# Score products of two steps issued together, in two row groups of TensorE

## The chip, the cores and the metric

The kernel runs on one core of one Trainium2 chip. The metric is the device time of one execution in microseconds (us). Before the change it is 1093.41 us, the median of 3 runs (1091.19 to 1095.31).

## The reference, cut to what matters

Two layers work on x of 16 sequences of 128 tokens and 256 features: an attention and an FFN, twice. The change lies in the attention of the second layer:

```
x = x + L0_xattn(layernorm(x), ctx)
x = x + L0_ffn(layernorm(x))
x = x + L1_xattn(layernorm(x), ctx)        # this one
x = x + L1_ffn(layernorm(x))

def L1_xattn(q, latent_kv, Wq, Wkv, Wout):  # 16 heads of 16 features
    qh = heads(q @ Wq.T);  kh, vh = heads(latent_kv @ Wkv.T)
    scores = einsum('bhqd,bhkd->bhqk', qh, kh) / sqrt(16)
    scores = where(causal, scores, finfo.min)
    return (softmax(scores) @ vh, heads joined) @ Wout.T
```

A score product of one head is 128 queries by 128 keys, with a contraction over 16 features only.

## The kernel before, in words

Everything is float32. Each engine has its own program, written out by hand; the engines keep step by semaphores, and each runs its own instructions strictly in order. The second attention is a software pipeline of 64 steps (16 sequences, 4 steps each), run by every engine as `body3`, one call for each iteration: iteration i does each part for the step that lies that part's lag behind it (`S3, T3, O3, R3, U3, Y3 = 4, 6, 8, 9, 10, 11`).

One step is four heads of one sequence. The queries and keys of step k sit in a band of 32 partitions, w = k mod 4, so that the contraction uses 32 rows of TensorE, and its row group is that of the band. The four 128x128 score blocks of a step fill one PSUM bank, and it is bank w. A float32 product shows in the trace as two matmul records, so the four products of a step are eight records.

What TensorE does in one iteration, in this order:

- `project` (L726 and the three-product helper L452 to L454): queries and keys of the next two sequences, in iterations 0, 1 and 2 of every 8; bank 6.
- `scores3`: one identity matmul of 512 columns that writes the causal mask into the bank (L742), and the four score products on top of it (L748).
- `turn_weights` (L803, L809): in the first 11 iterations alone, transposes of the FFN's weights through bank 7; the next one waits until ScalarE and VectorE have both read the one before.
- `mix3` (L776): probabilities times values of the step four behind the scores. For the first step of a sequence (iterations 0 and 4 of 8) it waits until ScalarE has copied bank 5, which holds the sequence before (`m3_out`).
- `turn_back` (L790): in iterations 0 and 4 of 8.
- `transpose3` (L761): transposes of the probabilities of the step two behind the scores, all through bank 4; each waits until VectorE has copied bank 4 of the one before (`t3_out`).
- `project_out`: L819 in iterations 1 and 5, L826 in iterations 2 and 6.

VectorE does in one iteration: `row_max3` (L1484, waits for `s3_mm`), `weights_lo` (L1530, L1532, first 11 iterations), `normalise3` (L1505, L1508), `probs_out3` (L1495, the copy of bank 4), `add3` (L1522), and a quarter of `quantise_x` (L1549 to L1565: layernorm and fp8 scales of the finished sequence). ScalarE does `project` (L919), `exps3` (four exponentials, L1112, wait for the row maximum), `mixed_out` (L919 to `late`, the copy of bank 5, in iterations 3 and 7), `weights_hi` and `ctx_out3` (L919 to `arena`, iterations 1 and 5).

Before the change `scores3` runs in every iteration and waits for the exponentials that have read its bank, four steps back. `scores` of the first attention (L539) is a second place that matters below: it makes four float32 products of 64 rows by 128 columns and alternates between rows 0 to 63 with one bank and rows 64 to 127 with another.

Of the kernel before, what the change touches and what calls it, by code (L numbers as in the profile page):

```python
# [29 lines left out]
P = 128  # L30
# [31 lines left out]
def build(nc, a, out):  # L62
    with ExitStack() as ctx:
        def sb(name, shape, dt=F32):
            return ctx.enter_context(nc.sbuf_tensor(name, shape, dt))

        def sem(name):
            return ctx.enter_context(nc.semaphore(name))
# [8 lines left out]
        identb = sb("identb", [P, P], BF16)  # L77
        mask = sb("mask", [P, 4, P], BF16)
# [52 lines left out]
        def carve(region, at, parts, shape, dt=F32):  # L131
            n = int(np.prod(shape))
            if dt == BF16:
                v = region[0:parts, at:at + (n + 1) // 2].bitcast(BF16)
                v = v[:, 0:n]
            else:
                v = region[0:parts, at:at + n]
            names = "abcd"[:len(shape)]
            if len(shape) > 1:
                v = v.rearrange(f"p ({' '.join(names)}) -> p {' '.join(names)}",  # L140
                                **{k: s for k, s in zip(names[1:], shape[1:])})
            return v
# [49 lines left out]
        q3 = carve(raw, 8448, P, [2, 2, DC, GT])  # L192
        k3 = carve(raw, 10496, P, [2, DC, GT])
# [34 lines left out]
        def bank(i):  # L228
            return ps[:, i, :]

        def bank16(i):
# [39 lines left out]
        s3_mm, s3_max, s3_exp, t3_mm, t3_out = (sem("s3_mm"), sem("s3_max"), sem("s3_exp"), sem("t3_mm"),  # L271
                                                sem("t3_out"))
# [20 lines left out]
        def wait(eng, s, v):  # L293

            if isinstance(v, int) and v <= 0:
                return
            eng.wait_ge(s, v)
# [21 lines left out]
        def stage(g, i, lag, steps, groups=NG):  # L319

            if isinstance(g, int):
                f = g * steps + i - lag
                if f < 0 or f >= groups * steps:
                    return None
                return f // steps, f % steps
            back = -((i - lag) // steps)
            return g - back, (i - lag) % steps
# [16 lines left out]

        STEPS3, NG3 = 16, 4
        S3, T3, O3, R3, U3, Y3 = 4, 6, 8, 9, 10, 11


        W_TURNS = 2 * DC * 2 + NF // 2
# [96 lines left out]
        def _(pe):  # L446
            mm = nc.tensor.matmul
# [9 lines left out]
            for n, (kind, m) in enumerate(PREP):  # L457
# [4 lines left out]
                if kind == "x":  # L462
                    pe.wait_ge(xn_ready, GB * (m + 1))
                    for k in range(GB):
                        for c in range(DC):
                            last = nc.tensor.transpose(to[:, c, k * P:(k + 1) * P],
                                                       xn_all[:, (GB * m + k) % (NB // 2), c * P:(c + 1) * P],
                                                       ident[:])
                elif kind == "wc":
                    pe.wait_ge(ld_w if m < H0 // 2 else ld_wb, 32)  # L470
                    for c in range(DC):
                        last = mm(to[:, c, :], r_wq[:, m, c * P:(c + 1) * P], r_wkcq[:, m, :])
                elif kind == "qk":
                    pe.wait_ge(ld_w2, 16 * len(WEIGHTS2))
                    for k in range(4):
                        h = 8 * (m // 2) + m % 2 + 2 * k
                        r = slice(64 * (h % 2), 64 * (h % 2) + 64)
                        for half in range(2):
                            last = mm(to[:, k, half, :], r_wqrT[r, h // 2, half * HALF:(half + 1) * HALF],
                                      r_wkrT[r, h // 2, :])  # L480
                elif kind == "vo":
                    for k in range(2):
                        for odd in range(2):
                            h = 4 * m + 2 * k + odd
                            last = mm(to[64 * odd:64 * odd + 64, k, :], r_wkckv[:, h, :], r_woT[:, h, :])
                else:
                    pe.wait_ge(kv_ready, 2)
                    for k in range(4):
                        last = nc.tensor.transpose(to[:, k * P:(k + 1) * P],
                                                   kvd[:, 4 * m + k].rearrange("p a d -> p (a d)"), ident[:])  # L490
# [241 lines left out]

            def scores3(g, i):
                s = stage(g, i, S3, STEPS3, NG3)
                if s is None:
                    return
                grp, k = s
                f, half, b, w = STEPS3 * grp + k, 2 * grp + k // 8, k // 4 % 2, k % 4
                if k % 8 == 0:
                    pe.wait_ge(pj_out, 3 * half + 3)  # L740
                wait(pe, s3_exp, f - 3)
                mm(bank(w), identb[:], mask[:].rearrange("p k l -> p (k l)"), start=True, stop=False)  # L742
                r = slice(32 * w, 32 * w + 32)
                t = slice(b * P, (b + 1) * P)
                for ct in range(DC):
                    for e in range(2):
                        o = 2 * ct + e
                        last = mm(bank(w)[:, o * P:(o + 1) * P], q3[r, k // 8, e, ct, t], k3[r, k // 8, ct, t],  # L748
                                  start=False, stop=(o == 3))
                last.then_inc(s3_mm, 1)  # L750

            def transpose3(g, i):
                s = stage(g, i, T3, STEPS3, NG3)
# [76 lines left out]
            def body3(g, i):  # L830
                project(g, i)
                scores3(g, i)
                turn_weights(g, i)
                mix3(g, i)
                turn_back(g, i)
                transpose3(g, i)
                project_out(g, i)
# [1058 lines left out]
```

## Time and profile before

| | |
|---|---|
| median of 3 runs | 1093.41 us (1091.19 to 1095.31) |
| profiled execution: span | 1091.5 us |
| profiled execution: mean granted TensorE clock | 0.943 of full |
| TensorE matmul busy | 1006.2 us, 92% |
| VectorE busy | 712.1 us, 65% |
| ScalarE busy | 453.7 us, 42% |
| GpSimd busy | 395.2 us, 36% |
| second attention (first mask to the transposes behind the last scores) | 761.4 to 976.4 us |

The times of the runs are measured apart from the profile; the profiled execution gives only its span, from its first to its last instruction, which lies 1.9 us under the median and inside the range of the runs. In the rows below a clock of 1.00 is 2.4 GHz and 0.50 is 1.2 GHz. A row of a timeline gives the start, the time until the last of the merged records ended, the engine, the line, the operation, and in brackets how long the engine sat idle before it and what ended that. Records overlap in their ends, so the time that a group really occupies TensorE is read from its start to the start of the next group.

### The profile page before, as it was taken

Reading aid. Unit: us, or ns where it says so; the run is one execution under the profiler, and the core shown is the slowest. Engines: PE = TensorE matmul, PEld = TensorE weight load, DVE = VectorE, ACT = ScalarE, POOL = GpSimd, SP = SyncE. Lnnn points to the kernel's source line nnn. Section 1 sums busy time; section 2 is a strip of 40 time slices with the busy share of each in tenths; the row PEclk is TensorE's granted clock in tenths of the full one; section 3 lists DMA queues with packets and bytes.
Section 4 is the critical chain, followed back from the end, with each engine's and each line's share of the span. In section 5 each row is a group of like instructions: output and inputs, shape, how many; then the busy total and the mean of one; then the engine's idle time right before and its main releaser. Section 6 shows DMA issues by size and latency. Waiting matters only on the chain.

```text
span 1091.5 us, 21391 instructions
## 1 busy us (share of the span) xinstructions
PE 1006.2 (92%) x7492; PEld 840.4 (77%) x7492; DVE 712.1 (65%) x1438; ACT 453.7 (42%) x1365; POOL 395.2 (36%) x446
## 2 busy tenths in 40 slices
PE   3999999999999999977878999987999999987997
PEld 3888888888888888866767888875777777765885
DVE  5577676767676767647996334342357777787984
ACT  2544343434343434344413443433334544443552
POOL 3165454545454545427734342530000000101331
PEclk9999999999999999997888999996579999998997
DMA  9210000000000000002020000000000000000000
GB/s 376 90 81 2 1 1 0 0 0 0 0 0 0 0 0 0 0 1 70 13 53 1 1 0 0 0 0 1 1 1 2 1 0 0 0 1 1 20 19 39
DMA packets 5384, 21.14 MB, mean 19 GB/s; under 512 B 1848, under 2 KB 2112, under 8 KB 4384
## 3 DMA queue, kind: packets, MB, share of 16 engines
q1 hardware_dynamic: 4224, 18.51, 4.5%
q0 software_dynamic: 544, 1.44, 0.5%
q10 hardware_dynamic: 576, 0.66, 0.2%
q8 instruction: 24, 0.39, 0.2%
q14 instruction: 16, 0.13, 0.0%
HBM read 18.51 MB, written 2.10 MB: 19 GB/s over the span
## 4 chain that ended last, share of the span: by engine, by line
PE 60%; issue 16%; DVE 12%; POOL 5%; ACT 4%; DMA 1%; ACTq 0%; POOLq 0%; DVEq 0%
PE ps L452 7%; PE ps L748 6%; PE ps L454 5%; PE ps L453 5%; PE ps L587 5%; POOL hT_lo L1767 4%; PE ps L522 4%; PE ps L539 3%; PE ps L761 3%; PE ps L568 2%; PE ps L776 2%; DVE arena L1258 2%; PE ps L553 2%; PE ps L826 1%; PE ps L742 1%
## 5 line engine op out<-in xcount | busy, mean ns | idle before, releaser
L1686 POOL TENSOR_TENSOR arena<-arena 96x256 f32<-96x256 f32 x256 | 208.9, 835 | 214.7 <-DVE arena L1258 214.6
L943 ACT ACTIVATE arena<-ps,arena 128x128 f32<-128x128 f32 x256 | 90.4, 365 | 198.6 <-DVE arena L1268 190.8
L1257 DVE TENSOR_TENSOR arena<-ps,rope_c 96x512 f32<-96x512 f32 x128 | 87.8, 686 | 128.3 <-PE ps L454 128.2
L452 PE MATMUL ps<-xn_lo,wc_hi 128*96 (+1 forms) x512 | 154.1, 301 | 1.0 <-ACTq L316 0.9
L919 ACT ACTIVATE arena<-ps 128x256 f32<-128x256 f32 (+2 forms) x260 | 110.0, 479 | 106.1 <-PE ps L553 44.7
L454 PE MATMUL ps<-xn_hi,wc_hi 128*96 (+1 forms) x512 | 143.4, 280 | 0.0
L453 PE MATMUL ps<-xn_hi,wc_lo 128*96 (+1 forms) x512 | 143.0, 279 | 0.0
L1767 POOL TENSOR_TENSOR hT_lo<-arena,hT_hi 128x512 fp32r<-128x512 f32 x64 | 83.7, 1330 | 111.4 <-ACT hT_hi L1054 111.3
L1112 ACT ACTIVATE late<-ps,arena 128x128 f32<-128x128 f32 x256 | 73.0, 368 | 103.9 <-DVE arena L1484 103.9
L452 PEld LDWEIGHTS ps<-xn_lo,wc_hi 128*96 128x96 f32 x512 | 82.3, 161 | 29.0 <-issue 18.5
L1384 DVE SCALAR_TENSOR_TENSOR x<-ps,arena,x 128x256 f32 (+1 forms) x128 | 53.1, 477 | 73.1 <-PE ps L454 73.0
L1053 ACT ACTIVATE arena<-ps,arena 128x512 f32<-128x512 f32 x64 | 44.0, 688 | 119.2 <-PE ps L454 118.2
L1258 DVE TENSOR_TENSOR arena<-ps,rope_s 96x512 f32<-96x512 f32 x128 | 86.6, 677 | 0.0
L452 PE MATMUL ps<-fc_lo,hT_hi 128*128 128x256 f32 x256 | 74.6, 291 | 10.6 <-POOL hT_lo L1767 8.5
L748 PEld LDWEIGHTS ps<-arena 32*128 32x128 f32 x512 | 67.0, 200 | 21.8 <-issue 21.8
L453 PEld LDWEIGHTS ps<-xn_hi,wc_lo 128*96 128x96 f32 x512 | 82.7, 162 | 0.4
L454 PEld LDWEIGHTS ps<-xn_hi,wc_hi 128*96 128x96 f32 x512 | 82.8, 162 | 0.0
L748 PE MATMUL ps<-arena 32*128 32x128 f32 x512 | 79.9, 299 | 0.0
L1282 DVE TENSOR_TENSOR arena<-arena 128x512 f32<-128x512 f32 x64 | 77.5, 1210 | 2.2
L454 PE MATMUL ps<-fc_hi,hT_hi 128*128 128x256 f32 x256 | 73.8, 288 | 0.0
L453 PE MATMUL ps<-fc_hi,hT_lo 128*128 128x256 f32 x256 | 73.8, 288 | 0.0
L522 PE MATMUL ps<-arena,wqk 96*64 96x256 f32 x512 | 69.4, 386 | 0.0
(206 smaller groups left out, 2244.1 us busy)
## 6 DMA issues: line engine op xcount, KB each, us to landing
arena<-in_L_ffn_fc_w SPq DMA_DIRECT2D x2, 2048.0 KB, 9.9
x<-in_x SPq DMA_DIRECT2D x2, 1024.0 KB, 7.5
arena<-in_L_xattn_Wq SPq DMA_DIRECT2D x2, 1024.0 KB, 12.5
arena<-in_L_xattn_Wo SPq DMA_DIRECT2D x1, 2048.0 KB, 22.9
out_x<-x SPq DMA_DIRECT2D x4, 512.0 KB, 2.6
arena<-in_L_xattn_w_kc_q SPq DMA_DIRECT2D x2, 768.0 KB, 14.0
arena<-in_L_xattn_W_qr SPq DMA_DIRECT2D x1, 768.0 KB, 17.0
arena<-in_L_ffn_w_down SPq DMA_DIRECT2D x1, 704.0 KB, 4.0
```

What stands on the lines that cost most here:

```text
L452: mm(o, w_hi, m_lo, start=start, stop=False)
L453: mm(o, w_lo, m_hi, start=False, stop=False)
L454: return mm(o, w_hi, m_hi, start=False, stop=stop)
L522: last = mm(bank(BB)[64 * h:64 * h + 64, 0:GT], wqk[:, 2 * p + h, half, :], roped[:, p % 2, h, half * GT:(half + 1) * GT], start=(half == ...
L748: last = mm(bank(w)[:, o * P:(o + 1) * P], q3[r, k // 8, e, ct, t], k3[r, k // 8, ct, t], start=False, stop=(o == 3))
L919: return nc.scalar.activation(o, i, ACT.Copy)
L943: last = nc.scalar.activation(prob[:, p % 4, k, :], bank(SB + k // 2)[:, (k % 2) * P:(k % 2 + 1) * P], ACT.Exp, bias=nmax[:, p % 2, k:k + ...
L1257: V.tensor_tensor(t1[:, h, :], q, rc, ALU.mult)
L1258: V.tensor_tensor(t2[:, h, :], q, rs, ALU.mult).then_inc(q_scaled, 1)
L1282: V.tensor_tensor(prob[:, p % 4], prob[:, p % 4], rinv[:, p % 2, :].unsqueeze(2).to_broadcast([P, 4, P]), ALU.mult).then_inc(p_norm, 1)
L1686: last = G.tensor_tensor(roped[:, p % 2, h, lo:lo + GT], t1[:, h, lo:lo + GT], t2[:, h, other:other + GT], ALU.add)
L1767: G.tensor_tensor(hT_lo[:, e % 2, m, :], hT[:, m, :], hT_hi[:, e % 2, m, :].bitcast(F32), ALU.subtract).then_inc(h_lo, 1)
```

## The change

Every second call of `scores3` does nothing; the other makes the scores of two steps. It writes the masks of both banks first, and then goes through the four products, at each one first for the one step and then for the other: two bands of 32 rows and two banks in turn. Each step still signals `s3_mm` once, with its own last product. The wait for the exponentials is that of the second of the two steps, so both banks are free. The number of instructions is the same, and all other parts keep their lags.

```diff
+        ROWS3 = 2
...
             def scores3(g, i):
                 s = stage(g, i, S3, STEPS3, NG3)
-                if s is None:
+                if s is None or s[1] % ROWS3 != 0:
                     return
                 grp, k = s
-                f, half, b, w = STEPS3 * grp + k, 2 * grp + k // 8, k // 4 % 2, k % 4
+                f, half, b = STEPS3 * grp + k, 2 * grp + k // 8, k // 4 % 2
+                banks = range(k % 4, k % 4 + ROWS3)
                 if k % 8 == 0:
                     pe.wait_ge(pj_out, 3 * half + 3)
-                wait(pe, s3_exp, f - 3)
-                mm(bank(w), identb[:], mask[:].rearrange("p k l -> p (k l)"), start=True, stop=False)
-                r = slice(32 * w, 32 * w + 32)
+                wait(pe, s3_exp, f - 4 + ROWS3)
+                for w in banks:
+                    mm(bank(w), identb[:], mask[:].rearrange("p k l -> p (k l)"), start=True, stop=False)
                 t = slice(b * P, (b + 1) * P)
                 for ct in range(DC):
                     for e in range(2):
                         o = 2 * ct + e
-                        last = mm(bank(w)[:, o * P:(o + 1) * P], q3[r, k // 8, e, ct, t], k3[r, k // 8, ct, t],
-                                  start=False, stop=(o == 3))
-                last.then_inc(s3_mm, 1)
+                        for w in banks:
+                            r = slice(32 * w, 32 * w + 32)
+                            last = mm(bank(w)[:, o * P:(o + 1) * P], q3[r, k // 8, e, ct, t], k3[r, k // 8, ct, t],
+                                      start=False, stop=(o == 3))
+                            if o == 3:
+                                last.then_inc(s3_mm, 1)
```

## Rows read from the trace of the kernel before

**Rows 1.** The page: busy time, share and instructions of each engine.
```profile
PE 1006.2 (92%) x7492; PEld 840.4 (77%) x7492; DVE 712.1 (65%) x1438; ACT 453.7 (42%) x1365; POOL 395.2 (36%) x446
```

**Rows 2.** Busy time by stretch: PE, PEld, DVE, ACT, POOL, clock, DMA share, GB/s.
```profile
761.40:812.70 51.30, 50.54 (x275) 38.03 (x275) 20.29 (x36) 19.71 (x59) 1.16 (x4) 0.63 0.00 1
...
875.10:976.40 101.30, 99.57 (x863) 75.35 (x861) 80.05 (x214) 49.27 (x159) 9.58 (x26) 1.00 0.00 0
```

**Rows 3.** Timeline of TensorE, iterations 2 to 7 of one cycle of 8.
```profile
848.82 0.43 PE L776 MATMUL ps<-arena,late 128*32 128x128 f32 x8
...
849.67 1.03 PE L826 MATMUL ps<-arena 128*128 128x256 f32 x4
850.54 0.38 PE L742 MATMUL ps<-mask,identb 128*128 128x512 bf16 x1
850.85 1.15 PE L748 MATMUL ps<-arena 32*128 32x128 f32 x8
851.93 0.43 PE L776 MATMUL ps<-arena,late 128*32 128x128 f32 x8
...
854.53 0.42 PE L776 MATMUL ps<-arena,late 128*32 128x128 f32 x8 [0.29 <-ACT late L919]
...
856.13 1.15 PE L748 MATMUL ps<-arena 32*128 32x128 f32 x8
...
857.57 0.66 PE L761 MATMUL ps<-ident,late 128*128 128x128 f32 x4
...
861.70 1.15 PE L748 MATMUL ps<-arena 32*128 32x128 f32 x8
```

**Rows 4.** Timeline of TensorE, iteration 7 and iteration 2 of the next cycle.
```profile
863.14 0.66 PE L761 MATMUL ps<-ident,late 128*128 128x128 f32 x4
...
874.20 0.43 PE L776 MATMUL ps<-arena,late 128*32 128x128 f32 x8
```

**Rows 5.** Timeline of VectorE, the same cycle.
```profile
850.85 0.42 DVE L1522 TENSOR_TENSOR x<-x,ps 128x256 f32 x1 [0.29 <-PE ps L826]
...
852.04 0.69 DVE L1484 TENSOR_REDUCE arena<-ps 128x4 f32<-128x512 f32 x1
...
856.28 0.68 DVE L1495 COPY arena<-ps 128x512 f32<-128x512 f32 x1
...
861.21 0.68 DVE L1495 COPY arena<-ps 128x512 f32<-128x512 f32 x1
```

**Rows 6.** Timeline of ScalarE, iterations 3 and 4 of the same cycle.
```profile
852.76 1.14 ACT L1112 ACTIVATE late<-ps,arena 128x128 f32<-128x128 f32 x4 [1.97 <-DVE arena L1484]
853.78 0.61 ACT L919 ACTIVATE late<-ps 128x512 f32<-128x512 f32 x1
```

**Rows 7.** Timeline of TensorE, first attention: score products in two row groups.
```profile
307.81 0.72 PE L539 MATMUL ps<-arena 64*128 64x128 f32 x8
308.45 0.36 PE L452 MATMUL ps<-xn_lo,wc_hi 128*96 x1
```

**Rows 8.** Timeline of TensorE, iterations 11 to 15 of the second attention's first 16.
```profile
795.60 0.63 PE L761 MATMUL ps<-ident,late 128*128 128x128 f32 x4 [0.76 <-DVE arena L1495]
...
800.21 0.63 PE L742 MATMUL ps<-mask,identb 128*128 128x512 bf16 x1
800.77 2.07 PE L748 MATMUL ps<-arena 32*128 32x128 f32 x8
802.77 0.66 PE L776 MATMUL ps<-arena,late 128*32 128x128 f32 x8
...
810.85 1.15 PE L748 MATMUL ps<-arena 32*128 32x128 f32 x8
```

**Rows 9.** Busy time by stretch, columns as in rows 2, behind the idle time of rows 8.
```profile
796.00:798.00 2.00, 2.00 (x16) 1.46 (x17) 0.77 (x3) 1.62 (x5) 0.00 (x0) 0.74 0.00 0
```

**Rows 10.** The same view, in the first FFN.
```profile
552.00:556.00 4.00, 3.68 (x19) 3.17 (x20) 3.97 (x8) 0.60 (x2) 1.32 (x1) 1.00 0.34 111
```

**Rows 11.** Timeline of TensorE there.
```profile
552.32 0.47 PE L452 MATMUL ps<-xn_lo,fc_hi 128*128 128x512 f32 x1 [2.51 <-DVE fc_lo L1328]
```

## The prediction

> **What bounds the kernel now.** I read the page's engine shares first: TensorE's matmuls are busy 92% of the span [rows 1]. A share over all stages doesn't say what one stage waits for, so next comes the busy time by stretch for the second attention [rows 2]. Its first 51.3 us run at a mean clock of 0.63 and hold 12 of the 64 steps; behind them, to 976.4 us, the clock is 1.00, and in the last 101.3 us TensorE is busy 98% of the time, VectorE 79%, ScalarE 49%. So the stage is TensorE's. Then the timeline of one cycle of 8 iterations [rows 3, 4]: the same mix stands at 848.82 and at 874.20, so a cycle is 25.4 us, and the 163.7 us from 812.7 to 976.4 are 6.4 cycles. Last, the two engines beside it [rows 5, 6], since VectorE at 79% is close enough to take over.
>
> **The score products.** Mask to scores is 0.31 us and scores to mix 1.08 us [rows 3], so a step costs TensorE 1.39 us and two steps 2.78. The four products of a step lie in one row group: eight records take 1.15 us, and with a last one of 0.27 us they start 0.126 us apart. What two row groups in turn do is shown by the first attention: also eight records of 128 columns, in 0.72 us, 0.64 us to the next work [rows 7]; by the same arithmetic 0.064 us apart. I take this pace for 32 rows. Sixteen records are then 0.27 + 15 x 0.064 = 1.23 us, some 1.16 to the next start. A second mask behind the first adds between 0 and 0.31 us; I take 0.22, an estimate, since some of the 0.31 is the change to row groups, made once. A pair costs 0.22 + 0.31 + 1.16 = 1.69 us, and saves 2.78 - 1.69 = 1.09. Bounds: if row groups of 32 don't overlap, the sixteen take twice 1.08, and a pair saves only 0.09 (not less: the instructions are the same, and one change to row groups goes); if the pair takes exactly the time of one step, it saves 1.17. I take 1.09, by the nearest row. By the Trainium skill, page "TensorE: Matmul & The Clock Gate", Part 3, "Measured speedup vs the span model", tiles in different row groups start some 4 ns apart and the second costs next to nothing, which would be the 1.17 and 2.6 us less over 32 pairs.
>
> Over 32 pairs 1.09 is 35 us, if nothing else were late. Much is.
>
> **What is late instead, at full clock.** Zero is the mix of iteration 2 at 848.82, at which scores have just ended. All times below are from there.
> - Iteration 3 loses its scores. Mix and transposes take 0.85 each time (848.82 to 849.67), L826 0.87, so mix 3 starts at 1.72, the masks of iteration 4 at 2.57, and mix 4 could start at 2.57 + 1.69 = 4.26. But mix 4 waits for the copy of bank 5, which stands in ScalarE's queue behind the exponentials of iteration 3 [rows 6]; these wait for a row maximum at 852.04, and that stands in VectorE's queue behind the add at 850.85, which L826 released [rows 5]. Nothing in this chain waited for the scores that go: they ended at 851.93, just as VectorE came free. So mix 4 stays at 854.53, that is 5.71, and TensorE idles 1.45 us where it lost 0.36 (851.93 + 0.85 + 1.39 = 854.17; the row names 0.29). New wait: 1.09, a whole pair's gain. Behind the waiting mix stand all of TensorE's later instructions.
> - Iteration 5 has no scores. Its transposes stood at 857.57 and could come 1.39 earlier, at 856.18; but they need bank 4, whose copy began at 856.28 and takes 0.68 [rows 5]. With some 0.15 to pass the signal they start at 857.1: gained 0.46, not 1.39.
> - Iterations 6 and 7: TensorE would be 0.46 + 1.09 + 0.36 early at the transposes of iteration 7, more than VectorE allows: from 856.28 to 861.21 VectorE ran from one instruction to the next, none with a wait for another engine, so the copy at 861.21 doesn't move, and the transposes of iteration 7 follow it at 861.21 + 0.68 + 0.15 = 862.05, against 863.14 [rows 4]. Gained so far, over iterations 3 to 7: 1.09.
> - Iterations 0 to 2: the projections (12, 12 and 4 matmuls) stand ahead of scores or between transposes and fill what would be holes, so no wait is added. The scores of these three cost 3 x 1.39 = 4.17 before and, as two pairs, 2 x 1.69 = 3.38 after: 0.79 gained.
>
> Together 1.09 + 0.79 = 1.88 us in 25.4. In 6.4 cycles: 12.0 us. From below this is 0, if VectorE's and ScalarE's order holds the other half of the cycle too; from above 6.4 x 4 x 1.09 = 28.
>
> **The first 51.3 us.** At half clock a step is 0.56 + 2.00 us from mask to mix [rows 8]. Scaled like the full-clock pair, two take 0.43 + 0.56 + 2.15 = 3.14 in place of 5.12: 2.0 saved. By the mean clock of 0.63 some 38 of the 51.3 us are at half, where a step takes about twice as long; I count three of the six pairs at half clock and three at full: 3 x 2.0 + 3 x 1.09 = 9.3. Against it: in iteration 11 the transposes already wait 0.76 us for a copy that is late behind the last turn of weights [rows 8]; 1.39 us of scores stood ahead of them and go, so this wait takes all of that; and one cycle's new waits (1.09 and 0.93, less what the turns hide) come to some 1.9. I take 9.3 - 1.4 - 1.9 = 6.0 us, between 0 and 9.3.
>
> **The clock.** With nothing else the sum is -18.0 us. But TensorE now idles 1.45 and 0.93 us in each cycle, and the trace shows what that can do: after the idle 0.76 us at 795.60, among transposes and 32-row scores, the granted clock fell (0.74 in 796 to 798 [rows 9]), and stayed low until about 810 (2.07 us for a step's records at 800.77, 1.15 at 810.85 [rows 8]). The 0.36 us in each cycle were followed by none in 163 us. Nor does every long idle time bring a fall: 2.51 us before 552.32, among matmuls of 128 rows, left the clock at 1.00 [rows 10, 11]. A fall costs what the same work takes longer: scores of iteration 13 to scores of 15 are 10.08 us at half clock, iterations 5 to 7 are 5.57 at full [rows 3, 8], so 4.5 us. The new idle times stand among the same work as the one that was followed by a fall, but one fall is no rule, and which cycles are hit is not to be read ahead. I take two falls in six cycles: +9.0; bounds none and one in every cycle (+29).
>
> Sum: -12.0 - 6.0 + 9.0 = -9.0 us. The profiled execution's span of 1091.5 lies 1.9 under the median; the change is inside the span, so I set it off the median: 1093.4 - 9 = 1084.4. I say **1084 us**, its own range 1079 to 1090 (one to three falls).
>
> **Rivals.**
> - No fall of the clock: 1093.4 - 18 = 1075. For it: 2.51 us of idling left the clock at 1.00, and so did 0.36 in every cycle. Against: behind 0.76 it fell.
> - The clock falls in every cycle. One mechanism: mix 4 waits 1.45 us for bank 5, the clock goes to half, and stays there for some 13 us, as from 797 to 810, about half a cycle. Price 4.5 us each; four falls eat the 18 us, more make it slower. At six: 1093.4 - 18 + 27 = 1102.
> - VectorE and ScalarE set the cycle, which stays near 25.4: then only the first stretch gains, 1087, or less. For it: VectorE's busy 79% and the whole chain above. Against: iterations 0 to 2 are TensorE's own. A rule of the Trainium skill says the same, page "TensorEngine Tiling (Array Packing)", "PSUM Bottleneck": tiling speeds up TensorE but not the reading of PSUM, which may become the limit.
> - The change doesn't do what it says: 32-row groups don't overlap. A pair then saves 0.09, TensorE is as long as before and hides the waits: 3 us less at the best, and the order alone can cost as much: 1093. Against: rows 7.
>
> **Chances.** Two falls or so 0.42, no fall 0.22, fall in every cycle 0.16, VectorE's cycle 0.13, no overlap 0.07. What a measurement can tell from no change is 0.5%, here 5.5 us, so faster is below 1088. Faster: no fall whole, three quarters of the likeliest, some of VectorE's cycle: 0.56. Slower, above 1099: most of the fall in every cycle: 0.15. Same: 0.29. The range that leaves out 2 in 10 is 1073 to 1101.
>
> **What would show it.** The sixteen score records of a pair in 1.1 to 1.3 us, or the sixteen in 2.2 (no overlap). An idle time of about 1.4 us ahead of every second sequence's first mix, ended by ScalarE's copy, and one of about 0.9 ahead of the transposes of iteration 5, ended by VectorE's copy of bank 4. A cycle of 23.5 us at clock 1.00. Falls of the clock between 812 and 976 us, counted: none or more than four make the number wrong to one side or the other; so does a cycle that gains much more or less than 1.9 us.

## The result, and the profile after

The changed kernel takes 1072.88 us (median of 4 runs, 1071.06 to 1077.44), beside 1092.3 us for the kernel before on the same chip: a ratio of 0.9843, interval 0.9807 to 0.9879. The forecast was 1084 us, range 1073 to 1101; the time lies just below that range. The profiled execution took 1072.61 us, its span 1070.8 us against 1091.5, so 20.7 us of span are to be found. The kernel before comes at two levels, some 1088 us at a mean clock of 0.95 and some 1094 at 0.944, and the profiled execution, at 0.943, is of the upper one, so some 6 of the 20.7 us can be that level (e3, below). Line numbers behind the diff are 3 to 5 higher: the scores are L752, the masks L745, the mix L781, the transposes L766, the copy of bank 4 L1500, ScalarE's copies L924.

The page's line of engine shares of the changed kernel, as in [rows 1]:

```profile
PE 966.1 (90%) x7492; PEld 804.1 (75%) x7492; DVE 709.1 (66%) x1438; ACT 453.2 (42%) x1365; POOL 395.5 (37%) x446
```

TensorE lost 40 us of busy time with the same 7492 matmuls, twice what the span lost. Where the 20.7 us come from is read by stretch. The first fence is the kernel before, the second the changed one, columns as in [rows 2]: from the first mask to the mix of iteration 18, and from there to the mix of iteration 66, which is five cycles of eight iterations and, at the end of the work, a shorter sixth.

```profile
761.40:823.36 61.96, 61.20 (x361) 46.60 (x360) 27.17 (x54) 25.60 (x76) 1.55 (x4) 0.70 0.01 1
823.36:972.18 148.82, 146.52 (x1269) 111.61 (x1269) 116.04 (x310) 72.19 (x230) 13.29 (x36) 1.00 0.00 0
```

```profile
762.30:813.23 50.93, 44.56 (x369) 32.34 (x368) 26.48 (x54) 25.37 (x76) 1.55 (x4) 0.80 0.00 1
813.23:953.80 140.57, 126.50 (x1270) 91.28 (x1268) 114.29 (x309) 71.17 (x229) 13.31 (x36) 0.96 0.00 0
```

The first stretch gave 61.96 - 50.93 = 11.0 us, the cycles 148.82 - 140.57 = 8.25; behind the mix of iteration 66 the stage is 0.7 us shorter, and all that lies outside it another 0.7. The clock moved both ways: from 0.70 to 0.80 in the first stretch, from 1.00 to 0.96 in the cycles. And in the cycles TensorE, busy 146.5 of 148.8 us before, is now busy 126.5 of 140.6: it waits for 14 us.

For whom, the timeline of TensorE over one cycle of the changed kernel shows; its rows answer [rows 3, 4].

```profile
835.01 0.60 PE L745 MATMUL ps<-mask,identb 128*128 128x512 bf16 x2
835.55 1.16 PE L752 MATMUL ps<-arena 32*128 32x128 f32 x16
836.64 0.43 PE L781 MATMUL ps<-arena,late 128*32 128x128 f32 x8
...
839.30 0.59 PE L745 MATMUL ps<-mask,identb 128*128 128x512 bf16 x2
839.82 1.16 PE L752 MATMUL ps<-arena 32*128 32x128 f32 x16
842.26 0.43 PE L781 MATMUL ps<-arena,late 128*32 128x128 f32 x8 [1.28 <-ACT late L924]
...
844.84 0.63 PE L766 MATMUL ps<-ident,late 128*128 128x128 f32 x4 [0.77 <-DVE arena L1500]
...
845.52 0.59 PE L745 MATMUL ps<-mask,identb 128*128 128x512 bf16 x2
...
849.76 0.63 PE L766 MATMUL ps<-ident,late 128*128 128x128 f32 x4 [0.23 <-DVE arena L1500]
...
860.22 0.42 PE L781 MATMUL ps<-arena,late 128*32 128x128 f32 x8
```

Sixteen score records of two row groups take 1.16 us, where eight of one took 1.15 [rows 3]. The mix of iteration 4 stands 5.62 us behind that of iteration 2 (5.71 before), with 1.28 us of idling ahead of it; the transposes of iteration 5 wait 0.77 us, those of iteration 7 0.23. The cycle is 23.58 us here, and 25.4 before. ScalarE's and VectorE's timelines of the same cycle have the chain behind the 1.28 us, as in [rows 5, 6]:

```profile
840.49 1.14 ACT L1117 ACTIVATE late<-ps,arena 128x128 f32<-128x128 f32 x4 [1.88 <-DVE arena L1489]
841.50 0.61 ACT L924 ACTIVATE late<-ps 128x512 f32<-128x512 f32 x1
```

```profile
838.67 0.42 DVE L1527 TENSOR_TENSOR x<-x,ps 128x256 f32 x1 [0.29 <-PE ps L831]
...
839.76 0.69 DVE L1489 TENSOR_REDUCE arena<-ps 128x4 f32<-128x512 f32 x1
...
844.01 0.68 DVE L1500 COPY arena<-ps 128x512 f32<-128x512 f32 x1
...
848.94 0.68 DVE L1500 COPY arena<-ps 128x512 f32<-128x512 f32 x1
```

The add, the row maximum, the exponentials, the copy of bank 5, the mix: between the add and the row maximum stand 0.67 us of layernorm statistics (L1554, L1555), and from there each starts as the one before it ends. The two copies of bank 4 end at 844.69 and 849.62, and the transposes follow 0.15 us later.

A table of the waits of TensorE from 813.20 to 953.80 us adds the cycles up (us in total, times, longest):

```profile
PE ps L781 <- ACT late L924: 9.1, 7, 1.3
PE ps L766 <- DVE arena L1500: 4.4, 9, 0.8
```

Last, a fall of the clock, one of three in the cycles: the stretches around it, and the timeline there.

```profile
864.00:866.00 2.00, 0.65 (x16) 0.49 (x16) 1.74 (x5) 1.63 (x5) 0.63 (x2) 1.00 0.00 0
866.00:868.00 2.00, 2.00 (x16) 1.64 (x15) 0.77 (x3) 1.14 (x4) 0.00 (x0) 0.53 0.00 0
868.00:870.00 2.00, 1.71 (x16) 1.03 (x15) 1.82 (x7) 0.00 (x0) 0.00 (x0) 0.61 0.00 0
870.00:872.00 2.00, 2.00 (x28) 1.26 (x26) 1.76 (x5) 0.96 (x4) 0.00 (x0) 1.00 0.00 0
```

```profile
865.92 0.51 PE L781 MATMUL ps<-arena,late 128*32 128x128 f32 x8 [1.35 <-ACT late L924]
...
869.20 0.79 PE L766 MATMUL ps<-ident,late 128*128 128x128 f32 x4 [0.29 <-DVE arena L1500]
...
870.04 0.59 PE L745 MATMUL ps<-mask,identb 128*128 128x512 bf16 x2
```

Behind the idle 1.35 us the granted clock goes from 2.4 to 1.2 GHz, and is back before 870. From the waiting mix to the masks of iteration 6 it is 4.12 us here and 3.26 in the cycle above (842.26 to 845.52): 0.86 us lost. Part of that falls into waits that are there anyway: 0.29 is left of the 0.77 ahead of the transposes, and the later 0.23 goes. The cycles, by the mixes of iteration 2, are 23.39, 23.59, 24.10, 23.52 and 24.00 us; the two with a fall are 0.6 and 0.5 us longer than the rest. A third fall lies in the shorter last one.

### The profile page after: what moved, and what is told of

Read it like the earlier page. It is cut to its first block, busy times and chain, and to the rows that moved or that the text cites. A ratio compares the mean times of both kernels' runs of the same rounds, so it can differ in the third digit from the quotient of the medians.

```text
span 1070.8 us, 21388 instructions
## 1 busy us (share of the span) xinstructions
PE 966.1 (90%) x7492; PEld 804.1 (75%) x7492; DVE 709.1 (66%) x1438; ACT 453.2 (42%) x1365; POOL 395.5 (37%) x446
## 3 DMA queue, kind: packets, MB, share of 16 engines
q0 software_dynamic: 544, 1.44, 0.5%
## 4 chain that ended last, share of the span: by engine, by line
PE 53%; issue 18%; DVE 16%; POOL 5%; ACT 5%; DMA 1%; DVEq 0%; ACTq 0%; POOLq 0%
PE ps L453 7%; PE ps L455 5%; PE ps L454 5%; PE ps L588 5%; POOL hT_lo L1772 4%; PE ps L523 4%; PE ps L540 3%; PE ps L569 2%; PE ps L752 2%; PE ps L766 2%; DVE arena L1263 2%; PE ps L554 2%; PE ps L880 1%; DVE arena L1500 1%; PE ps L907 1%
## 5 line engine op out<-in xcount | busy, mean ns | idle before, releaser
L924 ACT ACTIVATE arena<-ps 128x256 f32<-128x256 f32 (+2 forms) x260 | 109.9, 480 | 101.8 <-PE ps L554 44.7
L453 PE MATMUL ps<-xn_lo,fc_hi 128*128 (+1 forms) x128 | 54.9, 429 | 14.1 <-DVE fc_lo L1333 9.0
L1795 POOL TENSOR_TENSOR late<-late,epst 128x1 f32<-128x1 f32 x16 | 3.0, 191 | 165.0 <-DVE late L1555 165.0
## 6 DMA issues: line engine op xcount, KB each, us to landing
arena<-in_L_xattn_Wo SPq DMA_DIRECT2D x1, 2048.0 KB, 22.9
```

What stands on the lines that cost most here:

```text
L453: mm(o, w_hi, m_lo, start=start, stop=False)
L924: return nc.scalar.activation(o, i, ACT.Copy)
```

## Experiments

Ten kernels ran. "Idle ahead of mix 4" is the wait shown at 842.26 above, "ahead of transposes 5" the one at 844.84.

**The two steps one behind the other (e1_pair_in_a_row).** The changed kernel, without the alternation:

```diff
-                for ct in range(DC):
-                    for e in range(2):
-                        o = 2 * ct + e
-                        for w in banks:
-                            r = slice(32 * w, 32 * w + 32)
+                for w in banks:
+                    r = slice(32 * w, 32 * w + 32)
+                    for ct in range(DC):
+                        for e in range(2):
+                            o = 2 * ct + e
```

> The changed kernel, but with the four products of the first step issued before the four of the second, so the pair is kept and the row groups don't alternate. Theory A (the gain is that matmuls of two row groups run side by side, and it needs the alternation): 16 records take about twice 1.08 us, a pair saves at most 0.1 us, the new waits on bank 5 and bank 4 stay, so no gain: 1090 to 1100 us. Theory B (the gain comes from issuing the steps in pairs: masks together, one change to row groups less): about 1073 us, as with alternation.

Measured: 1083.23 us (1080.29 to 1085.19), ratio 0.9928 [0.9904, 0.9952]. Its TensorE timeline:

```profile
842.87 1.71 PE L752 MATMUL ps<-arena 32*128 32x128 f32 x16
845.30 0.43 PE L781 MATMUL ps<-arena,late 128*32 128x128 f32 x8 [0.73 <-ACT late L924]
```

The sixteen records take 1.71 us, not 1.16 and not twice 1.15: by their starts, three records of the second step still begin within 4 to 6 ns of one of the first. The 0.55 us that the scores take longer come off the idle time ahead of mix 4 (0.73 in place of 1.28). Cycles without a fall are 24.55 to 24.66 us, where the kernel before has 25.4 and the changed one 23.4 to 23.6. So some half of the gain is two steps of different row groups put next to each other, the other half the alternation; neither theory had it so.

**The copy of bank 5 first (e2_bank5_copy_first).** In ScalarE's program, on the changed kernel:

```diff
-                exps3(g, i)
                 mixed_out(g, i)
+                exps3(g, i)
```

> The changed kernel with ScalarE's copy of bank 5 put ahead of the exponentials of the same iteration. Theory A (each wait hides another: without the wait for bank 5 TensorE runs into the copies of bank 4, since VectorE's order sets the rest): the 1.3 us of idle time ahead of the mix go, the wait ahead of the transposes of iteration 5 grows to about 1.6 us, a cycle of 8 iterations gets 0.6 to 0.7 us shorter than 23.5, 1067 to 1070 us in all. Theory B (the wait for bank 5 is a full price): a cycle gets 1.3 us shorter, about 1063 us. Theory C (the falls of the clock cost 4.5 us each as predicted and go with the idle time): 1055 to 1060 us.

Measured: 1063.91 us (1062.67 to 1065.75), ratio 0.9759 [0.9731, 0.9786]. The timeline of TensorE and the window over the cycles:

```profile
864.33 0.63 PE L766 MATMUL ps<-ident,late 128*128 128x128 f32 x4 [1.44 <-DVE arena L1500]
```

```profile
811.26:944.86 133.60, 120.95 (x1255) 88.14 (x1268) 113.28 (x309) 71.58 (x229) 13.28 (x36) 1.00 0.00 0
```

The wait ahead of mix 4 is gone, and the one ahead of transposes 5 grew from 0.77 to 1.44 us: half of what was won is lost to VectorE's copy of bank 4, as theory A had it. The cycle is 22.6 to 22.9 us and the clock stays at 1.00, behind idle times as long as those that brought the falls. The total came out some 3 us under A's, near B's 1063, but by an end of the stage that is 2.7 us shorter, which A had not priced, and not by cycles that are 1.3 us shorter.

**The same exchange in the kernel before (e3_before_bank5_copy_first).**

> The kernel before with the same exchange on ScalarE alone. Theory A: only the 0.3 us that the mix waits in a cycle go, and some at the end of the stage: 2 to 4 us less than before, 1088 to 1091 us. Theory B (the exchange is worth as much without the pairs): 9 us less, 1083 us.

Measured: 1081.97 us (1079.77 to 1088.81), ratio 0.9929 [0.9904, 0.9955]. The cycles are 25.0 us, 0.4 less, which is the 0.36 us of idling there. That is 2.5 us, and the end of the stage gives 2. The rest is the first stretch's, here from the load of the first mask's weights on, as the mask's own record is missing in this trace:

```profile
764.80:819.00 54.20, 51.99 (x355) 41.02 (x360) 27.05 (x54) 25.65 (x76) 1.55 (x4) 0.81 0.01 1
```

54.20 us at a clock of 0.81, with a step's scores each by itself, where the kernel before took 61.96 at 0.70 (this execution comes to the first mask 3.4 us later, so 4.4 of these 7.8 us are left in its time). The half-clock stretch of [rows 8, 9], 797 to 810, isn't there. By the runs it comes and goes: eight of the twelve take 1080 to 1084 us at a mean clock of 0.949 to 0.955, four take 1088 to 1089 at 0.944, some 7 us more. The kernel before does so too: of the 22 runs taken beside e1 to e4, seven are at 1087 to 1088 us and 0.951 to 0.954, fifteen at 1091.6 to 1095.3 and 0.942 to 0.946, none between. So the time is near B's 1083, but not by B's mechanism: level against level the exchange is worth 5 to 6 us (1088 to 1082, and 1094 to 1088.5), more than A's 2 to 4.

**Single steps in the first 16 iterations, pairs behind them (e9_pairs_after_first_16).** In `scores3` of the changed kernel:

```diff
-                if s is None or s[1] % ROWS3 != 0:
+                rows = 1 if isinstance(g, int) and g == 0 else ROWS3
+                if s is None or s[1] % rows != 0:
```

> The changed kernel, but with single steps, as before the change, in the first 16 iterations, and pairs from there on. Theory A (half of the gain lies in the first 16 iterations, where the pairs shorten the time at half clock): that half is gone, 1081 to 1084 us. Theory B (the gain is spread over the stage by the number of pairs, 26 of 32 behind the first 16 iterations): 1076 us.

Measured: 1083.16 us (1075.99 to 1083.23), ratio 0.99 [0.9867, 0.9933], in two levels: 1076 and 1077 at clocks of 0.944 and 0.948, four runs at 1083.2 and 0.937 to 0.940. The profile is of the lower level. Its first stretch, again from the load of the first mask's weights (PEld), then that load, the transposes of iteration 11 and the scores of iteration 15:

```profile
760.11:813.82 53.71, 51.37 (x363) 40.05 (x368) 26.97 (x54) 25.47 (x76) 1.55 (x4) 0.81 0.00 1
784.00:818.00 34.00, 32.30 (x304) 24.22 (x306) 22.02 (x49) 16.62 (x53) 2.44 (x7) 1.00 0.00 1
```

```profile
760.11 0.10 PEld L746 LDWEIGHTS ps<-mask,identb 128*128 128x128 bf16 x1
...
792.78 0.63 PE L767 MATMUL ps<-ident,late 128*128 128x128 f32 x4 [0.75 <-DVE arena L1501]
...
802.20 1.15 PE L753 MATMUL ps<-arena 32*128 32x128 f32 x8
```

By the median the pairs of the first 16 iterations are worth 10 us, as theory A had it. But most of that is clock. Up to the scores of iteration 15 this kernel and the kernel before run the same instructions: 42.09 us here, and 49.45 before (761.40 to 810.85, [rows 2, 8]). The clock alone thus makes 7.4 us. The transposes of iteration 11 wait here as in [rows 8], 0.75 and 0.76 us, and the clock fell behind the one wait and stayed at 1.00 behind the other, so that wait alone doesn't decide. Of the 11.0 us that the first stretch gave, 3.6 are left for the pairs. At nearly the same clock, 0.81 and 0.80, the stretch takes 53.71 us in e9, whose pairs of iterations 16 and 18 are in it, and 50.93 in the changed kernel. TensorE is busy 51.4 us in the one and 44.6 in the other, so the pairs do save 6.8 us there, and lose 4.0 of it to waits. The waits of TensorE in the first stretch of the changed kernel, for VectorE alone:

```profile
PE ps L808 <- DVE wgu_lo L1537: 3.6, 2, 2.2
PE ps L766 <- DVE arena L1500: 2.5, 2, 2.1
PE ps L814 <- DVE wd_lo L1537: 0.3, 1, 0.3
```

Before, this stretch had a single wait of 0.8 us. What the change brings there is therefore mostly clock, and 5.8 of the 7.4 us lie behind the mix of iteration 11, where the half-clock stretch of [rows 8, 9] is; between the two levels of e9, and of e3, lie some 7. That the upper level of e9 and e3 is that stretch is read from the lower mean clock of these runs; none of them was profiled.

**A longer wait for bank 5, before (e4_before_longer_wait) and after (e8_after_longer_wait).** Two copies that nothing reads, ahead of ScalarE's copy:

```diff
+        unread3 = carve(raw, 13088, P, [2, 432])
...
+                for part in range(2):
+                    copy(unread3[:, part, :], bank(5)[:, 0:432])
```

> The kernel before with two more copies of 432 columns of bank 5 (into memory that nobody reads) ahead of ScalarE's copy, so that TensorE idles some 1.4 us ahead of the first mix of every second sequence, as it does in the changed kernel, but with one-row-group scores in every iteration behind it. The waits themselves cost about 1.1 us in 7 cycles, 8 us. Theory A (how long a fall of the clock lasts is a matter of the work behind it; the 4.5 us that the prediction took hold where scores of one row group follow): several falls, each longer than 3.4 us, 1105 to 1120 us. Theory B (a fall behind such a wait is always short, about 3.4 us, and costs 0.5 us): 1100 to 1104 us.

> The changed kernel with the same two more copies of 432 columns ahead of ScalarE's copy of bank 5 that stretched the wait in the kernel before to 1144 us. TensorE then idles about 2.4 us in each cycle in place of 1.3. Theory A (in the changed kernel mostly transposes stand behind this wait, and the clock comes back after 3.4 us): falls in nearly every cycle, but short, 0.5 to 1 us each; with 1.06 us more waiting in 7 cycles 1080 to 1090 us. Theory B (a longer wait makes longer falls whatever stands behind): as in the kernel before, falls of 10 to 20 us, 1110 us or more.

Measured: on the kernel before 1143.85 us (1127.66, the profiled run, to 1147.65), ratio 1.05 [1.046, 1.0541]; on the changed kernel 1095.05 (1093.74 to 1096.16), 1.0023 [1.0004, 1.0043]. TensorE's timeline and a stretch behind it, first of the kernel before with the longer wait:

```profile
853.81 0.66 PE L777 MATMUL ps<-arena,late 128*32 128x128 f32 x8 [1.14 <-ACT late L920]
```

```profile
856.00:866.00 10.00, 9.64 (x49) 7.27 (x49) 5.78 (x15) 2.67 (x9) 0.00 (x0) 0.50 0.00 0
```

Then of the changed kernel with it, and its cycles:

```profile
847.47 0.43 PE L782 MATMUL ps<-arena,late 128*32 128x128 f32 x8 [2.12 <-ACT late L925]
```

```profile
815.27:973.55 158.28, 136.54 (x1257) 99.27 (x1272) 115.96 (x311) 80.77 (x255) 13.29 (x36) 0.87 0.00 0
```

In the kernel before, the idle time grew by 0.85 us a cycle, and the cycles became 27.6, 32.1, 31.0, 34.0 and 31.0 us: all but the first 4.7 to 7.7 us over the 26.3 that the wait alone makes (and the profiled run is the fastest of its five). The first has a fall of some 3.4 us, from 826 on, and is 1.3 us over. So a fall can cost the 4.5 us of the prediction, and more, in the kernel before. In the changed kernel, with 2.1 us of idling, cycles without a long fall are 25.4 and 25.8, with one 27.9 and 28.9: 2.5 to 3.5 us. A time between the two theories: falls there are both short and long (some 3.4 to 14 us), and the longer idle time (2.1 against 1.14 us) has the cheaper ones.

**A shorter wait, before (e11_before_short_wait).** One of the two copies, on the kernel before.

> The kernel before, with one copy of 432 columns of bank 5 (read by nothing) ahead of the copy that the mix waits for, so that the idle time ahead of mix 4 of a cycle grows from 0.36 us to some 0.9 to 1.0, less than the 1.35 us of the changed kernel. Theory A: with single-row-group scores behind the wait a fall of the clock is long (10 us and more at half clock, 3 us and more each); the cycles come out uneven, 26 to 31 us, and the time is 1105 to 1130 us. Theory B: the length of a fall follows the idle time alone, so a wait shorter than that of the changed kernel brings falls of 3.4 us at the most: cycles of 25.9 to 26.6 us, time 1095 to 1102 us.

Measured: 1095.58 us (1094.97 to 1097.29), ratio 1.0026 [1.001, 1.0042].

```profile
855.79 0.43 PE L777 MATMUL ps<-arena,late 128*32 128x128 f32 x8 [0.71 <-ACT late L920]
```

```profile
823.75:975.43 151.68, 143.37 (x1253) 111.60 (x1268) 115.97 (x310) 76.63 (x242) 13.28 (x36) 1.00 0.00 0
```

The idle time is 0.71 to 0.79 us, the cycles 25.8 us, the clock 1.00 throughout. It is theory B's time, and no fall at all. In the kernel before, 0.4 us more of idling divide no fall from a long one in nearly every cycle.

**A longer wait with the two steps in a row (e10_pair_in_a_row_longer_wait).** The edits of e1 and e8 together.

> The changed kernel with the four products of the one step ahead of the four of the other, and with the two copies of 432 columns of bank 5 (read by nothing) ahead of the copy that the mix waits for. The first edit alone gave 1083.2 us (10 over the changed kernel), the second alone 1095.1 (22 over it). Theory A: slower scores behind the wait make the falls of the clock longer, so the two edits cost more together than apart: 1112 us or more, with more half-clock time between 813 and 975 us than the second edit alone had. Theory B: the falls follow the wait alone, and the first edit's 10 us are partly hidden by the longer wait: 1098 to 1107 us, half-clock time as with the second edit alone (some 35 us).

Measured: 1093.37 us (1090.53 to 1109.41), ratio 1.0008 [0.9981, 1.0036]; the profiled run took 1100.65.

```profile
853.13 0.43 PE L782 MATMUL ps<-arena,late 128*32 128x128 f32 x8 [1.57 <-ACT late L925]
```

```profile
821.00:979.36 158.36, 141.06 (x1253) 107.04 (x1268) 115.44 (x310) 80.34 (x255) 13.29 (x36) 0.94 0.00 0
```

Theory A fell in this execution: the slower scores make no longer falls, three of some 3.4 us and one of some 10. The clock is 0.94 in the cycles where e8 has 0.87, and the median lies below even B's 1098; two of the ten runs took 1109 at a mean clock of 0.925. With 1.57 us of idling this kernel lost less clock than the kernel before with 1.14. What sets the length of a fall is not settled by these runs: neither the idle time alone nor the score products behind it order them.

**Four steps at once (e5_four_row_groups).** The changed kernel with all four row groups and banks in turn:

```diff
-        ROWS3 = 2
+        ROWS3 = 4
```

> The changed kernel with four steps together in place of two: four row groups and four banks in turn. Theory A (row groups run side by side, and the waits decide what it is worth): the 32 records of four steps take 1.1 to 1.4 us, about what eight take in one row group; but all four banks must have been read first, so the scores wait for the exponentials of the step just before, and a cycle gets longer: 1095 to 1115 us. Theory B (only two row groups run side by side): the 32 records take 2.2 us or more. Theory C (fewer instructions on the path are all that counts): 1055 to 1065 us.

Measured: 1091.09 us (1088.43 to 1093.75), ratio 0.9987 [0.9962, 1.0013].

```profile
873.56 0.81 PE L745 MATMUL ps<-mask,identb 128*128 128x512 bf16 x3 [2.45 <-ACT late L1117]
874.30 1.17 PE L752 MATMUL ps<-arena 32*128 32x128 f32 x32
```

Thirty-two records take 1.17 us: the score products of four steps cost what one step's cost. All of it is lost, since four free banks at once are there only when the last exponentials have been read: the masks wait up to 2.45 us, 21.2 us in twelve waits over the cycles, the transposes another 14.4, and the clock there is 0.93. It is theory A's mechanism, at a time somewhat under its range.

**Both waits eased (e7_bank4_copies_shared).** e2, and ScalarE takes the copies of bank 4 of the even steps:

```diff
+            def probs_out3(g, i):
+                s = stage(g, i, T3, STEPS3, NG3)
+                if s is None or s[1] % 2 != 0:
+                    return
...
+                copy(probT3[:, k % 2].rearrange("p o t -> p (o t)"), bank(4)).then_inc(t3_out, 1)
...
-                exps3(g, i)
                 mixed_out(g, i)
+                probs_out3(g, i)
+                exps3(g, i)
...
             def probs_out3(g, i):
                 s = stage(g, i, T3, STEPS3, NG3)
-                if s is None:
+                if s is None or s[1] % 2 == 0:
                     return
```

The last part is VectorE's, which keeps the odd steps.

> The changed kernel with ScalarE's copy of bank 5 ahead of the exponentials, and the copy of bank 4 of every even step on ScalarE, ahead of the exponentials, in place of VectorE. Theory A (behind the pairs it is VectorE's order that holds the cycle, by the copies of bank 4): the wait of 1.4 us ahead of the transposes of iteration 5 goes, VectorE has 2.4 us less in a cycle, and the cycle falls from 22.7 us to between 21.2 and 22, 1055 to 1060 us. Theory B (TensorE's own work sets the cycle again once bank 5 is free): no change against 1064 us.

Measured: 1054.48 us (1054.0 to 1058.78), ratio 0.9655 [0.9625, 0.9685], the fastest of all and inside theory A's range.

```profile
862.86 0.63 PE L766 MATMUL ps<-ident,late 128*128 128x128 f32 x4 [0.42 <-ACT arena L924]
```

```profile
812.69:939.84 127.15, 120.73 (x1255) 88.07 (x1268) 98.99 (x284) 82.46 (x251) 13.27 (x36) 1.00 0.00 1
```

Transposes 5 wait 0.42 us, the cycle is 21.7 to 21.9 us, and TensorE is busy 95% of it. So what kept the saved time from showing after the change were the reads of banks 5 and 4, as the timeline says. The Trainium skill, page "TensorEngine Tiling (Array Packing)", "PSUM Bottleneck", advises to share the reading of PSUM between ScalarE and VectorE once tiling has sped TensorE up; the trace agrees, with 1063.91 to 1054.48 us for that edit alone.

## Why the prediction missed, step by step

**The pair: right.** Masks to scores and scores to the next start are 0.54 and 1.09 us (835.01, 835.55, 836.64), 1.63 where 1.69 was forecast: a pair saves 1.15, forecast 1.09. The pace taken from [rows 7] was a little too slow: the second row group adds 0.01 us (1.16 against 1.15), and four add 0.02. The rule of the Trainium skill, page "TensorE: Matmul & The Clock Gate", Part 3, "Measured speedup vs the span model", that a tile in another row group starts some 4 ns behind the first and costs hardly more, agrees with these rows; by the trace's starts it is 6 to 7 ns here.

**What is late instead: right.** Mix 4 at 5.62 (forecast 5.71) behind ScalarE's copy, idle 1.28 to 1.35 (1.45); transposes 5 behind VectorE's copy, idle 0.77 (0.93); transposes 7 at 13.12 behind the mix of iteration 2 (13.23). Cycles without a fall are 23.4 to 23.6 us at clock 1.00, forecast 23.5. e2 and e7 show the causes by taking them away. The rival in which VectorE and ScalarE hold the whole cycle fell; no overlap fell too.

**The price of a fall: the failed step.** It said two falls at 4.5 us, +9.0. Three came, where the prediction looked for them, behind the wait of mix 4. Two cost 0.6 and 0.5 us; the third, from the last short cycle (21.98 us, against some 20.8 if it were shorter than the others by the 2.7 us of e2's), an estimated 1.2. Together 2.3, which is 6.7 us less than forecast. The size was taken from a stretch of the old kernel at half clock for some 13 us [rows 8, 9], which e9's execution doesn't have behind the same wait; these falls were over in some 3.4 (twice the missing share of the two windows, 2 x 2 x 0.47 + 2 x 2 x 0.39). And a part of each was hidden in waits for VectorE that would have been there at full clock. That the larger price is real shows in e4: 4.7 us and more a cycle in the kernel before. It didn't carry over to the changed kernel for two reasons. The same 3.4 us at half clock cost 1.3 us in e4's first cycle, where no wait for VectorE could hide a part, and 0.5 to 0.6 here: so much is shown. Why the falls here were over in 3.4 us is open after e8, e10 and e11. So 1075, the rival without any fall, has nearly the right number on a condition that didn't hold.

**The first stretch: right side, mostly another cause.** Forecast -6.0 us, all of it TensorE's work; measured -11.0. The pairs gave 3.6 of it, by the count under e9. Less work was saved than the 9.3 us of the sum (TensorE is busy 6.8 us less than in e9, which has two pairs of its own there), and the waits, priced at 3.3 us, took more: TensorE idles 6.4 us, where e9 has 2.3, for the turns of weights (2.21 us at once) and for bank 4 (2.05 at 792.77, forecast 2.15). The other 7.4 are a term that the sum didn't have: the half-clock stretch from 797 to 810 was taken as given. In the changed kernel the clock was low there for some 3.4 us only, by the stretches from 794 on:

```profile
794.00:796.00 2.00, 2.00 (x25) 1.39 (x24) 0.82 (x2) 0.90 (x4) 0.00 (x0) 0.61 0.00 0
796.00:798.00 2.00, 2.00 (x16) 1.53 (x15) 0.98 (x4) 1.14 (x4) 0.00 (x0) 0.53 0.00 0
798.00:800.00 2.00, 1.55 (x18) 0.99 (x12) 1.74 (x3) 0.91 (x4) 0.00 (x0) 1.00 0.03 8
```

e3 and e9, and the two levels of the kernel before, say that kernels with single steps there have it in some runs and not in others, at some 6 to 7 us a run. So a part of the measured gain is luck, the level that an execution fell into: against the lower level of the kernel before, 1088 us, the change is worth some 15 us. For the changed kernel three runs lie within 1071 to 1073.2 at mean clocks of 0.945 to 0.949, and one takes 1077.44 at 0.937; whether pairs keep the stretch away for good, four runs can't say.

So between the forecast -9.0 and the measured -20.7 us stand 6.7 us of falls that were too dear, and 5.0 in the first stretch: 7.4 of clock that the sum didn't have, less the 2.4 by which the pairs there fell short of 6.0. All else, 9.7 us with the 2.3 of falls in it, is the 12.0 of the sum.

## What to carry to other kernels

Score products over 32 rows were nearly free in further row groups (1.15 us for one step, 1.16 for two, 1.17 for four), but they are worth what the readers of PSUM let through: follow the chain behind each buffer through every engine's queue, take the new waits from there, and then move those readers (here 18 us more by two small edits to who copies which bank, and when). Before a forecast prices a clock fall, look at whether the same kernel shows it in some runs only, and don't carry its length or its price from one order of work to another. A half-clock stretch in the kernel before is a term of the sum, not a given.

## What the runs showed of the hardware that was not expected

- Two row groups overlap in part even when not alternated: sixteen records in 1.71 us in a row, 1.16 alternating, and twice 1.15 apart.
- Thirty-two records of four row groups take 1.17 us.
- Whether a short idle time of TensorE brings the clock down, and for how long, doesn't go by its length. One of 0.76 us in iteration 11 was followed by a fall in the kernel before and by none in e9 (0.75) and e3 (0.76), at the same place in the program. In the cycles 0.71 to 0.79 us (e11) brought none, 1.14 to 1.22 (e4) one of some 3.4 us and low clock for 10 us and more in the other cycles, 1.27 to 1.35 (changed kernel) falls of some 3.4 us in some cycles, 1.41 to 1.44 ahead of transposes (e2) none, 1.57 to 1.64 (e10) three falls of some 3.4 us and one of some 10, 2.1 (e8) both short and long.
